# Sixteen transfers ahead of VectorE's first turns, issued by two queues

**Profile.** How to read it: one execution, slowest core, us unless ns; L and a number is a source line. 1 busy time by engine, 2 the same in 40 slices (tenths; PEclk the granted TensorE clock), 3 DMA queues, 4 the chain that set the end, 5 groups by cost and what they waited for, 6 DMA issues and landing times.

```text
span 1460.6 us, 20831 instructions
## 1 busy us (share of the span) xinstructions
PE 1450.2 (99%) x6881; PEld 1188.0 (81%) x6881; DVE 1055.2 (72%) x2180; ACT 686.5 (47%) x1267; POOL 617.2 (42%) x532
## 2 busy tenths in 40 slices
PE   9999999999999999999999999999999998999999
PEld 7788888788888888888888888888888887888887
DVE  7999775878764686777587877568767757777752
ACT  5546552333323676776333333357676742333321
POOL 4774355577733000100445542324464464544221
PEclk9999999999999999999999999999999999999999
DMA  9999887878754878787687775489999986877635
GB/s 323 333 357 316 286 268 220 175 136 145 140 118 58 273 268 309 271 289 248 219 187 150 144 139 106 56 274 346 387 363 350 381 276 171 163 135 140 137 46 149
DMA packets 212454, 323.32 MB, mean 221 GB/s; under 512 B 28285, under 2 KB 77628, under 8 KB 211836
## 3 DMA queue, kind: packets, MB, share of 16 engines
q1 hardware_dynamic: 147900, 194.22, 41.3%
q0 software_dynamic: 29744, 64.57, 24.4%
q10 hardware_dynamic: 34704, 63.19, 11.8%
HBM read 136.55 MB, written 160.08 MB: 203 GB/s over the span
## 4 chain that ended last, share of the span: by engine, by line
PE 83%; DMA 5%; DVE 3%; issue 3%; POOL 2%; SPq 2%; ACT 1%; ACTq 0%; DVEq 0%; POOLq 0%
PE bank L822 12%; PE bank L823 12%; PE bank L824 12%; PE bank L912 7%; PE bank L913 7%; PE bank L914 7%; PE bank L891 7%; PE bank L892 7%; PE bank L893 7%; PE bank L804 6%; DMA residual<-x 3%; SPq L499 1%; POOL residual L686 1%; DVE rows_out L1203 1%; DMA rows_in<-node_z 1%
## 5 line engine op out<-in xcount | busy, mean ns | idle before, releaser
L822 PE MATMUL bank<-w_high,h_low 128*128 128x512 f32 x876 | 362.8, 414 | 0.0
L823 PE MATMUL bank<-w_low,h_high 128*128 128x512 f32 x876 | 345.4, 394 | 0.0
L824 PE MATMUL bank<-w_high,h_high 128*128 128x512 f32 x876 | 342.2, 391 | 0.0
L1064 ACT ACTIVATE h_high<-h_pre 128x500 fp32r<-128x500 f32 x120 | 74.6, 622 | 398.6 <-DVE h_pre L1380 398.6
L695 POOL DMA_INDIRECT node_z<-rows_out,into_i x80 | 133.3, 1666 | 180.7 <-ACT rows_out L1077 135.0
L824 PEld LDWEIGHTS bank<-w_high,h_high 128*128 128x128 f32 x876 | 164.6, 188 | 37.7
L1143 DVE TENSOR_TENSOR h_low<-bank,h_high 128x512 fp32r<-128x512 f32 x146 | 100.6, 690 | 130.4 <-ACT h_high L998 125.9
L891 PE MATMUL bank<-xt_low,w_high 128*128 128x500 f32 x480 | 187.9, 392 | 3.9 <-DVE h_pre L1371 3.9
L912 PE MATMUL bank<-w_high,h_low 128*125 128x512 f32 x480 | 190.5, 397 | 0.2 <-DVE h_low L1386 0.2
L913 PE MATMUL bank<-w_low,h_high 128*125 128x512 f32 x480 | 189.6, 395 | 0.0
L914 PE MATMUL bank<-w_high,h_high 128*125 128x512 f32 x480 | 189.0, 394 | 0.0
(11 more groups left out here) (123 smaller groups left out, 2275.8 us busy)
## 6 DMA issues: line engine op xcount, KB each, us to landing
node_x<-xn ACTq DMA_DIRECT2D x237, 256.0 KB, 4.1
rows_in<-node_z SPq DMA_DIRECT2D x158, 256.0 KB, 4.7
node_z<-rows_out SPq DMA_DIRECT2D x142, 256.0 KB, 3.1
key_row<-rows_in SPq DMA_DIRECT2D x384, 64.0 KB
out<-rows_out SPq DMA_DIRECT2D x79, 256.0 KB, 4.9
rows_in<-x SPq DMA_DIRECT2D x78, 256.0 KB, 5.4
residual<-x SPq DMA_DIRECT2D x78, 256.0 KB, 5.0
rows_in<-node_x SPq DMA_DIRECT2D x24, 256.0 KB, 6.1
```

The costliest lines, as they stand in the source:

```text
L822: nc.tensor.matmul(psum, low[:, k, :], w_high("r", l)[:, k, :], start=(k == 0), stop=False)
L823: nc.tensor.matmul(psum, high[:, k, :], w_low("r", l)[:, k, :], start=False, stop=False)
L824: last = nc.tensor.matmul(psum, high[:, k, :], w_high("r", l)[:, k, :], start=False, stop=(k == K - 1))
```

**Timings so far.**

| what | us |
|---|---|
| median of 3 runs (1461.4 to 1463.65) | 1463.56 |
| the profiled execution, its own time | 1462.42 |
| its span in the trace | 1460.6 |
| PE busy (99% of the span) | 1450.2 |
| DVE (VectorE) busy (72%) | 1055.2 |
| ACT (ScalarE) busy (47%) | 686.5 |
| POOL (GpSimd) busy (42%) | 617.2 |

**Reference program.**

```python
def _sage_conv(x, src, dst, Wp, bp, Wl, bl, Wr):
    h = jax.nn.relu(x @ Wp.T + bp)
    agg = jax.ops.segment_sum(h[src], dst, num_segments=N)
    cnt = jax.ops.segment_sum(jnp.ones((src.shape[0],), x.dtype), dst, num_segments=N)
    agg = agg / jnp.maximum(cnt, 1.0)[:, None]
    return agg @ Wl.T + bl + x @ Wr.T
...
h = jnp.maximum(_layernorm(x, axis=-1), 0.0)
# layers 0 and 1: _sage_conv, then relu and layernorm (g, b); layer 2: _sage_conv
x = x + _L0_gnn_ref(h, edge_index, ...)
```

**Patch.** In each layer, SyncE issues the quadrant transfers with a = 0, 1 of the first group that VectorE turns (group 2), and ScalarE issues those with a = 2, 3, behind the same waits. The call stands in ScalarE's program after its `xt_high` of tiles 6 and 7 and ahead of `h_high` of group 0. The other groups are as before.

```diff
@@ -494,7 +494,7 @@
                 else:
                     sp.wait_ge(late_added, LATE * l)
                     sp.wait_ge(e_block_turned, blocks_turned_until(l, PE_TURNS))
-                for a in range(QUADS):
+                for a in range(QUADS // 2 if g * GROUP == PE_TURNS else QUADS):
                     for q in range(QUADS):
                         sp.dma_start(quads[a * BLOCK:(a + 1) * BLOCK, g % 2, :, q, :],
                                      rows_in[q * BLOCK:(q + 1) * BLOCK, slots:slots + GROUP, a * P:(a + 1) * P]
@@ -1077,6 +1077,23 @@
                 S.activation(rows_out[0:EDGE_ROWS, slot, :], bank[4 + t % 4][0:EDGE_ROWS, :], ACT.Identity,
                              scale=share[0:EDGE_ROWS, t:t + 1]).then_inc(e_out, 1)
 
+            def load_first_quads(l):
+
+                g = PE_TURNS // GROUP
+                slots = (g * GROUP) % IN_RING
+                for i in range(GROUP):
+                    act.wait_ge(e_gathered[slots + i], edge_dma(l, g * GROUP + i, IN_RING))
+                if l == 0:
+                    act.wait_ge(placed, EDGE_TILES)
+                else:
+                    act.wait_ge(late_added, LATE * l)
+                    act.wait_ge(e_block_turned, blocks_turned_until(l, PE_TURNS))
+                for a in range(QUADS // 2, QUADS):
+                    for q in range(QUADS):
+                        act.dma_start(quads[a * BLOCK:(a + 1) * BLOCK, g % 2, :, q, :],
+                                      rows_in[q * BLOCK:(q + 1) * BLOCK, slots:slots + GROUP, a * P:(a + 1) * P]
+                                      ).then_inc(e_quads_loaded[g % 2], DMA)
+
             for l in range(LAYERS):
                 for i in node_steps(l):
                     for u in units_at(l, i + AHEAD_STD):
@@ -1106,6 +1123,7 @@
 
                 for t in range(2 * EDGE_TURNS_AT, 2 * GROUP):
                     edge_xt_high(l, t)
+                load_first_quads(l)
                 for m in range(GROUP):
                     h_high_of(l, 0, m)
                 for s in range(EDGE_TILES):
```

**Predicted.** The prediction took TensorE, busy for 99% of the span, as the bound. Its layer terms 1.3 + 1.3 + 1.1 = 3.7 us slower gave 1467.3 us, range 1463 to 1473.

**Effect.** Change in run time: +0.49%.

The median went from 1463.16 us (1461.4 to 1463.65, six runs) to 1470.04 us (1467.67 to 1471.37, six runs): ratio 1.0049, 95% interval 1.0038 to 1.0061, 6.9 us slower. The profiled execution took 1470.91 us with a span of 1469.2 us.

A forecast was written before the change was run, and what follows sets the result against it.

The forecast's parts named there:

- The third layer's wait: Third layer, TensorE: 5.0 us wait behind the late first h_high replaces the 3.9 us wait for transfers; 1.1 us more.
- The first two layers: First and second layer: ScalarE's issues delay h_high by 3.3 us, about 2.04 us absorbed, 1.3 us reaching TensorE in each.
- The cost of an issue: ScalarE's queue, before the first h_high: 0.66 us an issue, as on SyncE, 5.3 us for the eight.
- The other side: ScalarE issues quickly, h chain not held, third layer's 3.9 us wait goes unreplaced: 1459.7 us; chance of faster 0.08.

**Why the prediction was right in direction and short in size.**

**The cause.** The kernel became 6.9 us slower because ScalarE, which works in order, spent 5.8 to 6.8 us a layer issuing its eight transfers ahead of the first `h_high`, and TensorE's next projections hang on that through VectorE. In the third layer ScalarE also stood 3.2 us ahead of these issues, until the gathers had landed. Two runs show it from both sides: with SyncE issuing all sixteen and ScalarE held as long by copies that feed nothing, the kernel took 1471.73 us; with the same eight issues put into ScalarE's idle time between the `h_high`'s, it took 1458.14 us, beside 1464.00 us for the kernel before on that chip.

**The total.** The forecast was 1467.3 us, 3.7 us slower, in a range of 1463 to 1473 us; 1470.04 us lies in it, with about half of the loss foreseen.

**The third layer's wait.** The prediction said that TensorE's 3.92 us wait for the transfers would go and a wait of about 5.0 us for the held h chain would take its place, 1.1 us more. That is what happened: the wait is for `h_pre`, and 4.75 us long. The first `h_high` was to be 7.0 us later, and was 7.1, in part by luck: the issues took 5.80 us and not 5.3, but the gathers were in 4.28 us after the start of `xt_high` of tiles 6 and 7, and not 4.71 as in the kernel before. The layer's edge work (from TensorE's turns of tiles 6 and 7 on) became 1.74 us longer, not 1.1. The forecast left out that TensorE's granted clock is low behind such a wait, and for longer in the changed kernel. Stretches of the kernel before (us, PE busy, PEclk, DMA share, GB/s):

```profile
1228.40:1231.40 3.00, 3.00 (x7) 0.50 0.91 214
1232.00:1235.00 3.00, 3.00 (x15) 1.00 0.56 101
```

and of the changed kernel:

```profile
1227.90:1230.90 3.00, 3.00 (x7) 0.50 0.65 168
1230.90:1233.00 2.10, 2.10 (x6) 0.50 0.74 203
1233.40:1235.80 2.40, 2.40 (x12) 1.00 0.50 111
```

PEclk 0.50 is 1.2 of 2.4 GHz. In both kernels TensorE comes out of the wait at that level, but after 4.75 us it stays there until 1233 us, some 5.1 us, and after 3.92 us until about 1231.5, some 3.1 us. By their starts in the timeline, 12 matmuls stand 0.415 us apart instead of 0.225 in the changed kernel, about 7.5 in the kernel before: 4.5 x 0.19 = 0.85 us more. With the 0.83 us of longer wait it is 1.7 of the 1.74 us.

**The first two layers.** The prediction put 1.3 us on each: eight issues of 5.3 us in all, hence `h_high` 3.3 us later, of which 2.04 us would be absorbed. This is the term that was mis-sized: the edge work of the two layers became 2.98 and 2.30 us longer. The larger part of the miss is the issuing. It took 6.77 and 6.09 us, so `h_high` came 4.44 and 3.81 us later. The smaller part is what is absorbed, 1.5 us and not 2.0. ScalarE's idle time ahead of each `h_high` was taken for the slack, but the slack is that of the way through VectorE (`h_low`, the running sum, `h_pre`) to TensorE's bank, and VectorE's lateness lasts. Up to the wait for `h_pre` itself, of 2.08 and 1.46 us, about 2.35 us was absorbed, more than forecast. The rest came afterwards. TensorE waited 0.41 us for `xt_low` and 0.28 for `h_low` in the first layer and 0.25 for `h_low` in the second, where the kernel before had one such wait, of 0.24 us in the first. Its busy time grew by 0.47 and 0.59 us; the likely reason is that the matmuls, which by their rows last 0.39 us and start 0.225 us apart, lose this overlap at each wait.

**The cost of an issue.** The forecast took 0.66 us, SyncE's spacing, for ScalarE too. ScalarE's eight took 0.85, 0.76 and 0.72 us each in the three layers (6.77, 6.09 and 5.80 us in all). The median of its 24 issues was 0.660 us; what the forecast missed were the longer ones, up to 1.78 us, in the first layer.

**The other side.** The way to a faster kernel that the prediction named was an h chain that is not held, with the third layer's 3.9 us wait gone. The run with the issues between the `h_high`'s did that, by place and not by quick issues, and was 5.9 us faster than before, by medians. It gained more than the wait, mainly because the low clock behind it went too: in the third layer's edge work TensorE's idle time fell by 3.7 us and its busy time from 246.31 to 244.79 us, at a mean granted clock of 1.00 where it was 0.99.

**What to carry to other kernels.**

Issuing is work of the engine whose queue is used: here 0.72 to 0.85 us a transfer on ScalarE, in program order, ahead of everything that follows. Before moving issues to another engine, find what that engine does next and who waits for it, and put the issues where it idles anyway, in portions no longer than the gap. The slack to compare with is that of the whole way to the bottleneck, not the idle time of the one engine.

**What the runs showed of the hardware.**

- A transfer's issue is mostly steady and now and then long: on ScalarE's queue 0.615 us at least, 0.660 at the median, 1.78 at most (24 issues in the changed kernel); on SyncE's 0.585, 0.602 and 2.39 (360 issues). While ScalarE issued beside it, SyncE's median was 0.60 to 0.62 us in the three layers, and 0.60 in the same places before the change, so the second queue did not slow its usual issue. With four transfers on ScalarE, the four took 4.71 us in the first layer and 2.87 in the second. What makes the long ones was not tried.
- TensorE's granted clock stood at 0.50 behind waits of 3.92 us (the kernel before), 4.50 us (ScalarE held by copies) and 4.75 us (the changed kernel). Behind shorter waits it stood at 1.00: in the 2.2 us that follow the 1.46 us wait in the changed kernel's second layer, in the 2.5 us behind the 2.08 us wait in its first, and in the 2.8 us behind a wait of 2.16 us with four transfers on ScalarE.
